# A graph-attention kernel whose long two-input VectorE operations read one input from PSUM

## The edit

Two small rows (the identifiers 0 to 19 and the node keys) and the row of flags `same_node` are copied into unused columns of PSUM banks 3 and 7, and the compares and fill scans read them there. Mask scans, whose second input is not used, are given a PSUM column as that input. The shifted scores of a group stay in the PSUM bank in which TensorE turned them (`line`), so the exponential's running value, its product and the final weights have one input in PSUM; the SBUF buffers `buf_X` and `buf_Q` of the softmax give way to it, except for the weights' destination. Three register expressions write a remainder of a power of two as a bitwise and; a wait for the first four score columns is added before the first group.

```diff
@@ -215,7 +215,7 @@
         is_before = arena[:, o:o + TILES * BLK].rearrange("p (t j) -> p t j", j=BLK)
         first_i, last_i = (arena[0:1, o + RUN * H + n * NB:o + RUN * H + (n + 1) * NB].bitcast(I32) for n in range(2))
         o += SPREAD_RING * QUAD * SPREAD * H
-        keep, reset, first_mask, last_mask, buf_F, buf_M, buf_X, buf_U, buf_N, buf_R, buf_Q = (
+        keep, reset, first_mask, last_mask, buf_F, buf_M, buf_X, buf_U, buf_N, buf_R, _ = (
             arena[:, o + n * SCAN:o + (n + 1) * SCAN] for n in range(NSCAN))
         filled_in = arena[0:TURN_ROWS, o:o + RUN * H].rearrange("p (h n) -> p h n", h=H)
         node_block = arena[:, o:o + TILES * BLK].bitcast(I32).rearrange("p (t j) -> p t j", j=BLK)
@@ -397,6 +397,11 @@
         turn_bank, alpha_bank = bank[3], bank[7]
         JOIN_AT, FACTORS_AT, OLD_AT = GL, GL, GL + 64
         assert JOIN_AT + 6 * CHUNKS <= 512 and FACTORS_AT + PIECES <= OLD_AT and OLD_AT + H <= 512
+
+        ids_row = bank[3][:, 480:480 + SPREAD]
+        keys_row = bank[3][:, 448:448 + TILES]
+        same_row = bank[7][0:TURN_ROWS, 0:RUN]
+        assert JOIN_AT + 6 * CHUNKS <= 480 and NB <= 448 and 448 + TILES <= 480
 
         def alphas_in_bank(g):
             return alpha_bank[:, 0:blocks_of(g) * H].rearrange("p (b h) -> p b h", h=H)
@@ -846,7 +851,7 @@
                 new = nc.values_load_multi_w_load_instructions(
                     job_wait[0:1, j, :], engines=[POOL], min_val=0, max_val=16,
                     skip_runtime_bounds_check_because="the table holds nothing but 0 and 16")[1]
-                at_least = [pool.snap(new[j - i - 1] + (y_landed(i) - 16)) for i in ahead]
+                at_least = [pool.snap((new[j - i - 1] & 16) + (y_landed(i) - 16)) for i in ahead]
                 for n, i in zip(at_least, ahead):
                     pool.wait_ge(y_sent[i % Y_RING], n)
                 pool.sem_inc(pool_mark, 1)
@@ -1027,8 +1032,8 @@
                                                                          max_val=2 ** 31 - 1, skip_runtime_bounds_check_because="any word may stand there")[1]
                                 for row in (words, home_words))
                         word, at_homes = word_of[q % WORDS], homes_of[q % WORDS]
-                        mid = pe.snap((at_homes // 256) % 128 + 1)
-                        last = pe.snap((at_homes // 256 ** 3) % 128 + 1)
+                        mid = pe.snap(((at_homes // 256) & 127) + 1)
+                        last = pe.snap(((at_homes // 256 ** 3) & 127) + 1)
                         if q == 0:
                             pe.wait_ge(rescaled, g + 1)
                         pe.wait_ge(spread_ready, quad + (q + 1))
@@ -1368,11 +1373,11 @@
                     chained(dve.tensor_tensor(t, t, half_v, ALU.mult))
                     chained(dve.scalar_tensor_tensor(y, t, 1.5, y, ALU.add, ALU.mult))
 
-            def exp(to, x, u, n, r, q):
-
-                link(dve.tensor_scalar(r, x, LOG2E, EXP_LOW * LOG2E, ALU.mult, ALU.max))
-                link(dve.tensor_scalar(n, r, ROUND, ROUND, ALU.add, ALU.subtract))
-                link(dve.tensor_tensor(r, r, n, ALU.subtract))
+            def exp(to, x, scaled, u, n, r, q):
+
+                link(dve.tensor_scalar(scaled, x, LOG2E, EXP_LOW * LOG2E, ALU.mult, ALU.max))
+                link(dve.tensor_scalar(n, scaled, ROUND, ROUND, ALU.add, ALU.subtract))
+                link(dve.tensor_tensor(r, scaled, n, ALU.subtract))
                 link(dve.tensor_scalar(u.bitcast(I32), n, 127.0, 2.0 ** 23, ALU.add, ALU.mult))
                 link(dve.tensor_scalar(q, r, EXP2_COEF[0], None, ALU.mult))
                 for c in EXP2_COEF[1:]:
@@ -1491,7 +1496,9 @@
             dve.wait_ge(node_block_in, 16 * TILES)
             dve.wait_ge(starts_zeroed, 16)
             dve.wait_ge(consts_ready, 5)
-            node_bc = node_keys[:, :].unsqueeze(2).to_broadcast([P, TILES, BLK])
+            link(dve.tensor_copy(keys_row, node_keys[:, :]))
+            link(dve.tensor_copy(ids_row, ids[:, 0:SPREAD]))
+            node_bc = keys_row.unsqueeze(2).to_broadcast([P, TILES, BLK])
             for n, op in enumerate((ALU.is_lt, ALU.is_le)):
                 link(dve.tensor_tensor(is_before, node_block, node_bc, op))
                 link(dve.tensor_reduce(inside[:, n, :], is_before, AX_X, ALU.add))
@@ -1602,10 +1609,11 @@
 
             dve.wait_ge(starts_in_sem, 16)
             dve.wait_ge(start_rows_in, 16)
+            link(dve.tensor_copy(same_row, same_node))
             link(dve.tensor_copy(starts_in[:, 0:H], start_rows[:, :]))
             values = starts_in.rearrange("p (n h) -> p h n", h=H)
             for h in range(H):
-                dve.tensor_tensor_scan(filled_in[:, h, :], same_node, values[:, h, :], 0.0, ALU.mult, ALU.add)\
+                dve.tensor_tensor_scan(filled_in[:, h, :], same_row, values[:, h, :], 0.0, ALU.mult, ALU.add)\
                     .then_inc(filled_ready, 1)
             dve.wait_ge(score_dT_done, H)
 
@@ -1626,14 +1634,14 @@
                 dve.wait_ge(scan_read, g + 1)
                 link(dve.memset(first_mask[:, 0:1], 1.0))
                 link(dve.memset(last_mask[:, n - 1:n], 1.0))
-                link(dve.tensor_tensor_scan(first_mask[:, 1:n], keep[:, 1:n], keep[:, 1:n], 1.0, ALU.mult, ALU.bypass))
-                link(dve.tensor_tensor_scan(last_mask[:, 0:n - 1][:, ::-1], keep[:, 1:n][:, ::-1], keep[:, 1:n][:, ::-1], 1.0,
-                                            ALU.mult, ALU.bypass))
+                unread = ids_row[:, 0:1].to_broadcast([P, n - 1])
+                link(dve.tensor_tensor_scan(first_mask[:, 1:n], keep[:, 1:n], unread, 1.0, ALU.mult, ALU.bypass))
+                link(dve.tensor_tensor_scan(last_mask[:, 0:n - 1][:, ::-1], keep[:, 1:n][:, ::-1], unread, 1.0, ALU.mult, ALU.bypass))
                 link(dve.tensor_copy(ends[:, 4:5], keep[:, 0:1]))
                 link(dve.tensor_copy(ends[:, 5:6], first_mask[:, n - 1:n]))
                 link(dve.tensor_scalar(inner[:, :], ends[:, 5:6], -1.0, 1.0, ALU.mult, ALU.add))
                 link(dve.tensor_tensor(hot[:, 0:blocks_of(g), :],
-                                       ids[0:BLK, 0:SPREAD].unsqueeze(1).to_broadcast([BLK, blocks_of(g), SPREAD]),
+                                       ids_row.unsqueeze(1).to_broadcast([BLK, blocks_of(g), SPREAD]),
                                        dst_rel[:, first_of[g]:first_of[g + 1]].unsqueeze(2)
                                        .to_broadcast([BLK, blocks_of(g), SPREAD]), ALU.is_equal))
 
@@ -1658,16 +1666,16 @@
                 keep, first_mask, last_mask, hot, ends, inner = masks(g)
                 n = kb_of(g) * BLK
                 link(dve.tensor_scalar(reset[:, 0:n + 1], keep[:, 0:n + 1], 1.0, BIG, ALU.subtract, ALU.mult))
-                F, M, X, U, V, R, Q = (b[:, 0:n] for b in (buf_F, buf_M, buf_X, buf_U, buf_N, buf_R, buf_Q))
+                F, M, U, V, R = (b[:, 0:n] for b in (buf_F, buf_M, buf_U, buf_N, buf_R))
                 both = slice(0, n, n - 1)
                 dve.wait_ge(eT_done, g + 1)
                 line = turn_bank[:, 0:n]
                 link(dve.tensor_tensor_scan(F, reset[:, 0:n], line, -BIG, ALU.add, ALU.max))
                 link(dve.tensor_tensor_scan(M[:, ::-1], reset[:, 1:n + 1][:, ::-1], F[:, ::-1], -BIG, ALU.add, ALU.max))
-                link(dve.tensor_tensor(X, line, M, ALU.subtract))
+                link(dve.tensor_tensor(line, line, M, ALU.subtract))
                 link(dve.tensor_copy(ends[:, 0:2], M[:, both]))
-                exp(X, X, U, V, R, Q)
-                link(dve.tensor_tensor_scan(F, keep[:, 0:n], X, 0.0, ALU.mult, ALU.add))
+                exp(line, line, line, U, V, R, line)
+                link(dve.tensor_tensor_scan(F, keep[:, 0:n], line, 0.0, ALU.mult, ALU.add))
                 link(dve.tensor_tensor_scan(M[:, ::-1], reset[:, 1:n + 1][:, ::-1], F[:, ::-1], -BIG, ALU.add, ALU.max))
                 link(dve.tensor_copy(ends[:, 2:4], M[:, both]))
                 link(dve.tensor_tensor(ends[:, 3:4], ends[:, 3:4], inner[:, :], ALU.mult))
@@ -1679,10 +1687,10 @@
 
             def divide(g):
                 n = kb_of(g) * BLK
-                X, M = buf_X[:, 0:n], buf_M[:, 0:n]
+                line, M = turn_bank[:, 0:n], buf_M[:, 0:n]
                 if n > BLK:
                     link(dve.reciprocal(M[:, BLK:n], M[:, BLK:n]))
-                link(dve.tensor_tensor(X, X, M, ALU.mult))
+                link(dve.tensor_tensor(line, line, M, ALU.mult))
 
             def join_pieces(g):
 
@@ -1697,7 +1705,7 @@
                 link(dve.tensor_tensor_scan(V[:, ::-1], back, F[:, ::-1], -BIG, ALU.add, ALU.max))
                 link(dve.tensor_tensor(X, M, V, ALU.subtract))
                 link(dve.tensor_copy(M[:, 0:1], V[:, PIECES - 1:PIECES]))
-                exp(X, X, U, V, R, Q)
+                exp(X, X, R, U, V, R, Q)
                 link(dve.tensor_tensor(X, X, S, ALU.mult))
```

(4 more changed lines are left out.)

## The computation

```python
def _L0_gnn_ref(x, edge_index, W, att_src, att_dst, bias):   # N = 3125, H = 8, C = 256
    h = (x @ W).reshape(N, H, C)
    a_src = jnp.einsum('nhc,hc->nh', h, att_src)
    a_dst = jnp.einsum('nhc,hc->nh', h, att_dst)
    src, dst = (edge_index[0], edge_index[1])
    e = jax.nn.leaky_relu(a_src[src] + a_dst[dst], NEG_SLOPE)
    m = jax.ops.segment_max(e, dst, num_segments=N)
    e = jnp.exp(e - m[dst])
    denom = jax.ops.segment_sum(e, dst, num_segments=N)
    alpha = e / (denom[dst] + EPS)
    msg = h[src] * alpha[:, :, None]
    out = jax.ops.segment_sum(msg, dst, num_segments=N)
    return out.mean(axis=1) + bias
...
x = x + _L0_gnn_ref(_layernorm(x, axis=-1), edge_index, ...)
x = x + _L0_ffn_ref(_layernorm(x, axis=-1)[None], ...)[0]    # 8 experts, the best 2 of each token
```

## Where the time went without the edit

| what | value |
| --- | --- |
| measured time, median of 3 runs | 1019.93 us (1015.24 to 1159.93) |
| span of the profiled execution | 1013.5 us |
| busy: PE, VectorE (DVE), ScalarE (ACT), GpSimd (POOL) | 669.1, 673.9, 355.2, 657.5 us |
| gathers of line 740 on GpSimd | 392, in all 396.6 us |
| share of line 740 in the chain that ended last | 17% |
| VectorE idle before line 1647, ended by a gather's landing | 74.7 us |
| a one-input operation of 128x384 from SBUF to SBUF (lines 1374, 1376, 1377) | 0.345 to 0.347 us |
| a copy of 128x384 (and smaller forms) from PSUM to SBUF (line 1745) | 0.512 us on average |
| a two-input operation of 128x384, both in SBUF (line 1685), or one in PSUM (line 1667) | 0.529, 0.528 us |

### One profiled run, no edit

One profiled execution on the slowest core, in us unless ns is written; L12 is line 12 of the kernel. 1 busy time (PEld: TensorE's weight loads), 2 busy tenths in 40 slices (PEclk: granted clock), 3 DMA queues, 4 the chain that ended last, 5 costly groups with the idle time before them and its releaser, 6 DMA issues.

```text
span 1013.5 us, 15559 instructions
## 1 busy us (share of the span) xinstructions
PE 669.1 (66%) x3740; PEld 603.6 (60%) x3741; DVE 673.9 (66%) x1844; ACT 355.2 (35%) x831; POOL 657.5 (65%) x705
## 2 busy tenths in 40 slices
PE   3982012428546275472656678699999998678996
PEld 2981001327545275472656678688888886567995
DVE  6988318727657276573876778557768868765663
ACT  3730003347645364241332210123322232335674
POOL 5777777777777777777777770244063275557876
PEclk9555555579877797776977798799999999789998
DMA  9634153578867677565664555098985772366874
GB/s 348 212 94 95 24 119 105 165 228 266 264 201 238 214 247 225 164 194 160 186 190 136 165 174 228 29 389 311 340 334 192 289 245 71 86 130 106 133 129 58
DMA packets 96984, 189.61 MB, mean 187 GB/s; under 512 B 24743, under 2 KB 54802, under 8 KB 95804
## 3 DMA queue, kind: packets, MB, share of 16 engines
q0 software_dynamic: 31680, 70.52, 28.6%
q1 hardware_dynamic: 50256, 72.93, 21.3%
q10 hardware_dynamic: 14960, 45.16, 11.5%
HBM read 124.74 MB, written 64.74 MB: 187 GB/s over the span
## 4 chain that ended last, share of the span: by engine, by line
PE 29%; DVE 23%; POOL 21%; issue 12%; DMA 8%; ACT 3%; DVEq 1%; ACTq 1%; POOLq 1%; SPq 0%; PEld 0%; PEldq 0%
POOL ring L740 17%; PE banks L1103 10%; PE banks L978 8%; PE banks L1162 3%; PE banks L1178 3%; POOL starts_table L793 2%; DMA ring<-agg_table 2%; DMA ring<-node_table,idx 2%; DMA out<-ring 2%; PE banks L932 2%; DVE arena L1379 2%; DVE ring L1804 1%; DVE arena L1684 1%; ACTq L1250 1%; ACT arena L1264 1%
## 5 line engine op out<-in xcount | busy, mean ns | idle before, releaser
L740 POOL DMA_INDIRECT ring<-node_table,idx x392 | 396.6, 1012 | 121.4 <-issue 113.8
L978 PE MATMUL banks<-arena,ring 128*128 128x160 f32 x1568 | 258.2, 329 | 36.7 <-ACT banks L1270 19.1
L978 PEld LDWEIGHTS banks<-arena,ring 128*128 128x128 f32 x1568 | 246.8, 213 | 48.7 <-issue 48.5
L1264 ACT COPY arena<-banks 128x400 f32<-128x400 f32 x200 | 88.4, 493 | 312.6 <-PE banks L978 196.6
L1103 PE MATMUL banks<-ring 128*128 128x256 f32 x544 | 120.5, 381 | 0.0
L854 POOL DMA_INDIRECT out<-ring x56 | 89.8, 1603 | 33.2 <-DMA out<-ring 16.8
L1103 PEld LDWEIGHTS banks<-ring 128*128 128x128 f32 x544 | 102.5, 190 | 13.4
L1754 DVE TENSOR_TENSOR arena<-hot,banks 128x640 f32<-128x640 f32 x84 | 64.6, 814 | 37.4 <-PE banks L978 35.1
L985 PE MATMUL banks<-ident,edge_e 128*128 128x128 f32 x25 | 7.1, 415 | 111.2 <-DVEq L1655 111.2
L1162 PEld LDWEIGHTS banks<-ring 128*128 128x128 f32 x448 | 61.1, 201 | 19.0 <-DVE ring L2020 15.8
L1162 PE MATMUL banks<-ring 128*128 128x128 f32 x448 | 63.7, 288 | 12.7 <-DVE ring L2020 12.3
(11 more groups left out here) (411 smaller groups left out, 1175.7 us busy)
## 6 DMA issues: line engine op xcount, KB each, us to landing
agg_table<-arena ACTq DMA_DIRECT2D x100, 400.0 KB
ring<-agg_table SPq DMA_DIRECT2D x25, 1600.0 KB, 8.5
ring<-slot_table SPq DMA_DIRECT2D x56, 130.0 KB, 2.6
ring<-node_table,idx POOLq DMA_INDIRECT x392, 3.0
ring<-in_x SPq DMA_DIRECT2D x8, 640.0 KB, 12.6
arena<-in_L_ffn_w SPq DMA_DIRECT2D x16, 256.0 KB, 8.6
node_table<-ring SPq DMA_DIRECT2D x5, 640.0 KB, 5.2
ring<-in_L_gnn_W ACTq DMA_DIRECT2D x1, 2048.0 KB, 9.1
```

Of the source, the lines that this page charges most:

```text
L740: pool.indirect_dma_start(rows[:, slot_of(b), :], None, node_table, bass.IndirectOffsetOnAxis(idx[:, b:b + 1], 0)).then_inc(got[got_of(g)] ...
L978: m = pe.matmul(columns[:, k, bass.ds(at * (UNIT * H), SPREAD * H)], lhs[:, k * P:(k + 1) * P], weights, start=False, stop=True, skip_grou ...
L1264: act.copy(stage[j][:, k * SLOTS * H:(k + 1) * SLOTS * H], views[k]).then_inc(drained, 1)
```

## Forecast, written ahead of the run

The prediction took GpSimd's gather issues to bound the kernel; 5.7 (node compares) + 2.9 (fill scans) + 7 (groups) - 1 (longer softmax) gave about 15 us, to 1005 us, between 992 and 1019.

## Timing with the edit

Faster: a run takes 1.7% less time than it did.

| | before | after |
| --- | --- | --- |
| measured time, median | 1017.83 us (1015.24 to 1159.93) | 1000.29 us (999.37 to 1001.77) |
| ratio, 95% interval | 1 | 0.983 (0.9807 to 0.9852) |
| span of the profiled execution | 1013.5 us | 1000.0 us |
| gathers on GpSimd, 392, in all | 396.6 us | 377.3 us |
| start of the last gather | 607.6 us | 588.6 us |

What follows compares the result with a forecast made beforehand.

Steps and rivals of the forecast that it cites:

- GpSimd's gather issues set the pace: Between about 57 and 608 us GpSimd issues 392 gathers nearly without a break; VectorE waits, so only shorter issues help.
- 5.7 us from the node compares: Two gather issues under the node compares, before the groups, give back 2.4 and 3.3 us.
- 2.9 us from the fill scans: Three gather issues under the eight fill scans give back about 0.95 us each.
- 7 us from the groups: Of the remaining 17 us excess spread over the groups, 7 us counted; the rest left to kept pairs and small operations.
- 1 us at the end: Loss from longer one-input softmax operations touching PSUM, mostly hidden in the wait for gathers, about 1 us exposed.
- only pairs: VectorE operations with two SBUF inputs, claimed to hold GpSimd back until they end; one issue took 1.56 us.
- the chain that ended last: All of the gain was claimed to lie on this chain.
- the 400 us behind the last gather: Stretch after the last gather, claimed just to move forward.
- the predicted size: Three 384-wide one-input softmax operations touching PSUM take 0.51 instead of about 0.35 us, some 0.5 us per group.

## Review

### Why the prediction was right, and where two steps were off

**What paces the kernel.** The prediction said that GpSimd's gather issues set the pace and that a shorter issue is what counts. That held. VectorE's busy time rose by 7 us (673.9 to 680.9) while the kernel fell by 17.5 us, from 1017.83 to 1000.29 us.

**The main cause.** In these runs a VectorE operation with two inputs in SBUF holds the GpSimd gather issue that begins inside it until it ends; with one input in PSUM it does not. Three unused 128x2688 products in each of six groups, with both inputs in SBUF, made 18 issues of 2.69 us instead of 0.95 and cost 27 us; the same products with one input in PSUM left the issues at 0.95 us and the kernel at 1015.63 us, no slower than before. After the change the summed issue time fell from 396.6 to 377.3 us, and the last gather started 19.0 us earlier. By the Trainium skill, "SBUF — State Buffer", section "Who interferes with whom", a VectorE instruction with two SBUF inputs contends with a GpSimd instruction that reads SBUF, and one with at most one SBUF input, outside the fast modes, does not. The traces agree for the indirect gathers: 2.69 us against 0.95 us.

**Which part brought it.** With the compares, fill scans, mask scans and the hot compare alone (and the register expressions) the kernel took 1001.6 us, 0.9843 of before, nearly the whole of the 0.983. With the softmax alone it took 1012.91 us, 0.9967 of before, and the register expressions alone gave 0.9971. So in the measured time the softmax brought little. All of these kernels contain the register expressions; counted from the kernel with nothing but them (1015.2 us), an estimate across runs taken apart, the compares and masks bring 13.6 us, the softmax 2.3 us and the whole change 14.9 us.

**The size of the sum.** The prediction took 5.7 us from the node compares, 2.9 us from the fill scans and 7 us from the groups, less 1 us at the end: 15 us to 1005 us. Lead at the same gathers: 6.2 us behind the node compares, 3.1 us more behind the fill scans, 9.7 us more up to the last gather. So the first two terms were good, and the third was too small by 2.7 us: the operations that kept both inputs in SBUF cost less than was allowed for them. Seven issues begun inside the second backward maximum scan after the change took 1.28 to 1.34 us, 2.5 us above 0.95 in all. The prediction also counted only pairs. A one-input operation of 128x2688 within SBUF, three to a group, lengthened issues to 1.5 us and more and cost 7 us in the one execution; three operations of that form in each softmax now have an operand in PSUM. Their share of the 9.7 us is small: in the trace of before three issues, of 1.03 to 1.09 us, began inside one of them, 0.4 us above 0.95 together (an estimate, as a shift in time would change which issues are caught). The forecast time also started from 1019.93 us, the median known then; it became 1017.83 us, which is 2.1 of the 4.7 us between 1005 and 1000.29.

**The step that failed: what lies behind the last gather.** The prediction said that all of the gain is on the chain that ended last, that the 400 us behind the last gather just move forward, and that about 1 us is lost. Of 19.0 us of lead at the last gather, 17.5 us were left at the scores of the last group (615.32 to 597.86), 16.05 us at the start of the projection (656.75 to 640.70), and 13.5 us at the end of the profiled executions. The traces of these two executions show three things on the way.

First, the last groups do not wait for gathers any more. In front of the last group but one VectorE's spreads wait 1.35 us at a time for TensorE, which adds the rows, and its scores follow without a wait for a gather, so an earlier gather comes too early to be of use. The timeline after, at that place:

```profile
561.46 0.82 DVE L1762 TENSOR_TENSOR arena<-hot,banks 128x640 f32<-128x640 f32 x1 [1.35 <-PE banks L983]
563.63 0.82 DVE L1762 TENSOR_TENSOR arena<-hot,banks 128x640 f32<-128x640 f32 x1 [1.35 <-PE banks L983]
564.37 0.42 DVE L1655 TENSOR_TENSOR edge_z<-ring,arena 128x256 f32<-128x256 f32 x1
```

Against the kernel with the compares and masks alone, the full change leads by 5.7 us at the last gather, by 2.8 us at the last scores, by 2.1 us at the projection (642.78 to 640.70) and by 2.0 us in the span.

Second, the softmax is longer: its three one-input operations take 0.56 to 0.57 us instead of 0.36 to 0.39 at 384 columns, and 0.42 to 0.43 us instead of 0.29 to 0.30 at the 256 columns of the last group. From the last scores to the projection it is 41.4 us before, 42.8 us after, 42.7 us with the softmax alone, and 42.1 us with the masks alone or the register expressions alone. So the softmax takes 0.6 to 0.7 us for one group, near the predicted size; the other 0.7 us is there without it.

Third, TensorE's clock fell for moments in the projection. Windows of before and of after (busy us of TensorE, its weight loads, VectorE, ScalarE and GpSimd with counts, then the granted clock, DMA share, GB/s):

```profile
715.00:725.00 10.00, 9.88 (x51) 8.73 (x50) 7.63 (x29) 4.37 (x6) 0.00 (x0) 1.00 1.05 398
725.00:735.00 10.00, 10.00 (x50) 8.86 (x49) 8.34 (x33) 2.02 (x3) 2.08 (x7) 1.00 0.69 246
735.00:745.00 10.00, 8.90 (x44) 7.29 (x44) 9.48 (x28) 2.51 (x4) 7.86 (x8) 1.00 0.62 209
745.00:755.00 10.00, 10.00 (x54) 8.79 (x53) 5.27 (x7) 2.67 (x4) 7.32 (x13) 1.00 1.02 415
```

```profile
715.00:725.00 10.00, 8.88 (x43) 7.26 (x42) 8.83 (x38) 3.22 (x6) 6.59 (x11) 0.98 0.79 283
725.00:735.00 10.00, 10.00 (x46) 8.56 (x45) 6.42 (x12) 2.27 (x5) 8.96 (x12) 0.85 0.83 305
```

The granted clock, the figure before the last two, falls to 0.85 (a mean of stretches at 2.4 GHz, which is 1.00, and at 1.2 GHz) behind a stretch in which TensorE was busy for 8.88 of 10 us. Before, it was busy for 8.90 us between 735 and 745 us, and the clock stayed at 1.00 in the next 10 us too, so these windows do not show what set off the fall. The chain of waits after shows the price twice:

```profile
723.79 8.70 PE banks L1108 x32
733.78 7.01 PE banks L1108 x32
...
806.34 8.70 PE banks L1108 x32
```

A set of 32 matmuls takes 8.70 instead of 7.01 us. The kernel with compares and masks alone has both of these, at 725.87 and 808.42 us; the ones with the softmax alone or the registers alone have none. The two sets lose 3.4 us; from the start of the projection to the end the lead shrinks by 2.6 us, so some 0.8 us came back elsewhere. Each kernel has one trace, and no run isolated what caused the dips.

**The rest.** The median fell by 17.5 us where the two profiled spans differ by 13.5. The profiled executions were not alike in this: that of after, 1001.77 us, was the longest of its four, and that of before, with a span of 1013.5 us, took about 1015.2 us by estimate (the runs with both figures lie 1.7 to 1.8 us above their spans), in the lower part of its kernel's (1013.1 to 1022.27 us beside the experiments). By the medians 1.5 of the 19.0 us of lead are lost, near the predicted 1 us; in the two traces it is 5.5 us. So the three things above explain these two executions, and how much of the lead an ordinary one loses stays open. In the traced pair two misses also offset each other: 3.4 us too little lead in front of the last gather (15.6 counted, 19.0 measured) and 4.5 us too little loss behind it. That 15 us came so near is in part luck. The register expressions may have 0.8 to 5 us of the fall in the median, and the prediction had no term for them; in the traces they leave no mark, so this stays open.

### What to carry to other kernels

Where GpSimd issues indirect DMA on the critical path, look in the timeline for issues longer than the median and at what VectorE runs inside them: a long two-input operation in SBUF can be made harmless by putting one input, even a small broadcast row or an unused operand, in PSUM, without making it shorter. Begin with the longest ones: here the wide compares, the fill scans and the masks brought nearly all of the gain. Then ask, at the end of the stage, what sets the pace when the issues no longer do, since gain behind that point can be lost.

### What the runs showed of the hardware

- A one-input multiply-and-add within SBUF ran 2688 columns in 1.78 us, and it lengthened the gather issues that began with it to 1.51 us, which ended about 0.3 us ahead of its end, and to 1.88 us one that had begun in a two-input compare just before it. A reduction of 3200 columns, also one input in SBUF, took 3.49 us, and issues within it stayed at 0.95 us, so what holds there is not one input in SBUF as such. By the Trainium skill, "SBUF — State Buffer", section "Who interferes with whom", `tensor_scalar` can enter a mode that takes the ports shared with GpSimd, and `tensor_reduce` on trn2 never contends. The traces agree in that the one lengthened issues and the other did not.
- Between chained operations that hold, separated by some 0.03 us, one issue gets through each time: three products of 2.96 us gave three issues of 2.69 us. In the trace of before, an issue that began inside an operation with two inputs in SBUF ended 0.75 to 0.82 us behind that operation's end, with compares of 3.49 us and scans of 0.96 us alike.
- Putting one of two inputs in PSUM cost VectorE nothing (products of 2.96 us either way, compares of 3.49 us before and after), while a one-input operation of 384 columns went from about 0.36 to 0.56 us.
